# Router weights in pieces, a second token tile with its own buffers, tile-wise norms, and a power in the last norm

**Profiler page.** How to read it: one execution, slowest core, us unless ns; L and a number is a source line. 1 busy time by engine, 2 the same in 40 slices (tenths; PEclk the granted TensorE clock), 3 DMA queues, 4 the chain that set the end, 5 groups by cost and what they waited for, 6 DMA issues and landing times.

```text
span 1114.1 us, 18349 instructions
## 1 busy us (share of the span) xinstructions
PE 1070.0 (96%) x6363; PEld 760.2 (68%) x6364; DVE 618.6 (56%) x1112; ACT 543.3 (49%) x900; POOL 339.5 (30%) x279
## 2 busy tenths in 40 slices
PE   6899999999999999999999999999999999999996
PEld 6654565646566456664367666778999999998874
DVE  3557684686946869378777664332222222223776
ACT  3467775687756876668845521112233222221213
POOL 1211111111111112012533046762466665524430
PEclk9999999999999999999999999999999999999998
DMA  6345505363244633327165016563444443314433
GB/s 190 114 122 160 153 30 142 118 176 114 61 121 123 181 85 95 115 75 219 30 196 163 1 38 236 191 207 103 155 153 153 138 158 102 135 65 115 143 94 113
DMA packets 106099, 141.61 MB, mean 127 GB/s; under 512 B 12784, under 2 KB 57328, under 8 KB 106032
## 3 DMA queue, kind: packets, MB, share of 16 engines
q1 hardware_dynamic: 89808, 103.48, 31.5%
q10 hardware_dynamic: 10944, 19.93, 5.1%
q0 software_dynamic: 5280, 17.31, 4.8%
HBM read 84.59 MB, written 56.10 MB: 126 GB/s over the span
## 4 chain that ended last, share of the span: by engine, by line
PE 79%; DVE 10%; ACT 7%; issue 2%; DMA 0%; POOL 0%; ACTq 0%; SPq 0%; DVEq 0%
PE scores L584 14%; PE scores L1371 13%; PE bank L1322 12%; PE bank L1396 10%; PE bank L577 7%; PE scores L657 5%; PE bank L704 5%; ACT probs L1499 4%; PE bank L1393 4%; DVE x L1008 2%; PE scores L599 2%; PE scores L1374 2%; PE scores L490 1%; DVE key_sum L1620 1%; PE bank L1351 1%
## 5 line engine op out<-in xcount | busy, mean ns | idle before, releaser
L1499 ACT ACTIVATE probs<-scores,shift_now 128x1024 f32<-128x1024 f32 (+3 forms) x296 | 272.9, 974 | 86.0 <-PE scores L1374 44.5
L1620 DVE TENSOR_TENSOR key_sum<-key_sum,probs 128x2048 f32<-128x2048 f32 (+3 forms) x92 | 192.8, 2095 | 58.2 <-ACT probs L1499 30.5
L1371 PE MATMUL scores<-q_stack,k_stack 96*128 96x512 f32 (+3 forms) x640 | 201.6, 416 | 5.6 <-ACT probs L1499 5.6
L1371 PEld LDWEIGHTS scores<-q_stack,k_stack 96*128 96x128 f32 x640 | 111.5, 192 | 138.2 <-ACT probs L1499 72.3
L1396 PE MATMUL bank<-probs,v_sb 128*32 128x512 f32 (+3 forms) x1184 | 135.7, 530 | 0.0
L584 PE MATMUL scores<-ffn_w,xt_h 128*128 (+1 forms) x624 | 130.9, 332 | 1.9 <-DVE xt_l L907 1.7
L584 PEld LDWEIGHTS scores<-ffn_w,xt_h 128*128 128x128 f32 x624 | 102.4, 189 | 11.3 <-issue 9.2
L1101 POOL TENSOR_TENSOR ffn_w<-raw,ones 128x1408 fp32r<-128x1408 f32 (+4 forms) x36 | 72.1, 2016 | 107.8 <-PE bank L577 98.0
L913 DVE TENSOR_TENSOR ht_l<-scores,ht_h 128x256 fp32r<-128x256 f32 x39 | 16.6, 425 | 147.1 <-ACT ht_h L778 147.1
L1105 POOL TENSOR_TENSOR ffn_w<-raw,ffn_w 128x1408 fp32r<-128x1408 f32 (+3 forms) x35 | 90.5, 2594 | 2.1
L657 PE MATMUL scores<-x1T_h,ffn_w 128*128 128x512 f32 x352 | 89.9, 392 | 0.0
(11 more groups left out here) (223 smaller groups left out, 1786.4 us busy)
## 6 DMA issues: line engine op xcount, KB each, us to landing
q_stack<-turn_scratch SPq DMA_DIRECT2D x48, 256.0 KB, 3.9
k_stack<-turn_scratch SPq DMA_DIRECT2D x48, 256.0 KB, 4.1
x_sorted<-zeros SPq DMA_DIRECT2D x39, 256.0 KB, 2.9
y_sorted<-y_tile ACTq DMA_DIRECT2D x39, 256.0 KB, 2.4
x_tile<-x_sorted ACTq DMA_DIRECT2D x37, 256.0 KB, 2.7
turn_scratch<-turned_h SPq DMA_DIRECT2D x32, 256.0 KB, 2.2
turn_scratch<-turned_l SPq DMA_DIRECT2D x32, 256.0 KB, 2.1
raw<-w_gate SPq DMA_DIRECT2D x8, 704.0 KB, 5.2
```

The lines of the kernel that those rows point to most:

```text
L1371: mm = nc.tensor.matmul(scores[:, p, hh, lo:CH], k_stack[0:3 * HD, h, j * P:(j + 1) * P], q_stack[0:3 * HD, i % 2, h, lo:CH], start=True, ...
L1499: nc.scalar.activation(exponents(g, slot)[:, 2 * p:2 * p + 2, lo:CH], scores[:, p, :, lo:CH], ACT.Exp, bias=shift_now[:, p:p + 1]).then_in ...
L1620: nc.vector.tensor_tensor(key_sum[:, :, lo:CH], key_sum[:, :, lo:CH], probs[:, slot % 4, :, lo:CH], ALU.add).then_inc(sum_dve, 1)
```

**Old kernel.**

| | before |
|---|---|
| median of 3 runs | 1116.42 us (1116.12 to 1120.35) |
| profiled execution, its own time | 1115.82 us |
| its span in the trace | 1114.1 us |
| TensorE matmuls busy | 1070.0 us (96%) |
| VectorE busy | 618.6 us (56%) |
| ScalarE busy | 543.3 us (49%) |
| GpSimd busy | 339.5 us (30%) |
| mean granted TensorE clock | 0.994 of full speed |

**Computes.**

```python
def layer(x):
    x = layernorm(x + attention(x))              # 16 heads of 32, q and k of unit norm, rotary on even heads
    scores = softmax(x @ gate_w)                 # 8 experts
    topk_w, topk_idx = top_k(scores, 2)
    g = silu(x @ w_gate[e]) * (x @ w_up[e])      # for the two chosen experts e, width 352
    routed = sum(topk_w * (g @ w_down[e]))
    shared = (silu(x @ sw_gate) * (x @ sw_up)) @ sw_down     # width 704
    return layernorm(x + routed + shared)

def layernorm(x, eps=1e-5):
    return (x - mean(x)) / sqrt(var(x) + eps)
```

**Patch.** It has five parts. The last 16 steps of the router, which stood in one piece after product 4 of the first shared half, are cut in four and stand behind the additions of tiles 4 to 7; the loading of the third weight piece waits for them, behind the stores of these tiles. The second token tile gets buffers of its own for its split (`xt_second_h`, `xt_second_l`), is turned between the gate and the up product of the first, and GpSimd splits the third weight piece after the last `hid_l` of the first shared half. After attention one tile is normalised in each iteration from the sixth on, where four were normalised in one, with `rstd` and `mean_over` doubled. In the second shared half the norm of the second chunk moves from product 8 to product 9 and its application from 9 to 10, and norms stand ahead of statistics. The last norm is made for three tiles and for one, with a power of -0.5 on GpSimd in place of the steps of `dve_rsqrt`; the stores come in another order, one of them from ScalarE's queue.

```diff
+        xt_second_h = at("xt_second_h", 189440, [P, KC, P], F32R)
+        xt_second_l = at("xt_second_l", 191488, [P, KC, P], F32R)
...
+        rstd = at("rstd", 207616, [P, 2, TPC], F32)
+        mean_over = at("mean_over", 207648, [P, 2, TPC], F32)
...
             for t in range(TPC):
                 store_half(t)
+            for t in range(TPC, 2 * TPC):
+                store_half(t)
             sp.wait_ge(router_steps, R_STEPS)
             load_piece(sp, 1, 2)
-            for t in range(TPC, 2 * TPC):
-                store_half(t)
...
-            for t in range(NT):
-                if t < NT - TPC // 2:
+            for t in list(range(NT - TPC)) + [NT - 2, NT - TPC, NT - 1]:
+                if t <= NT - TPC:
                     sp.wait_ge(out_ready, t + 1)
                 else:
-                    sp.wait_ge(last_ready, t + 1 - (NT - TPC // 2))
+                    sp.wait_ge(last_ready, t + 3 - NT)
                 sp.dma_start(out_rows[t * P:(t + 1) * P, :], x1[:, t]).then_inc(out_stored, 16)
...
+            first = isinstance(j, int) and j == 0
+            if first:
+                turn_x_tile(pe, 1, half, 1)
             if is_tile(j):
-                tile_product(up_tile, slot, UP).then_inc(tile_upped, 1)
-            if has_next(j):
+                tile_product(up_tile, slot, UP, j).then_inc(tile_upped, 1)
+            if has_next(j) and not first:
                 turn_x_tile(pe, j + 1, half, 1 - odd)
...
-                if t % 4 == 1 and 4 < t < NT:
-                    act_norm(act, t // 4 - 1, lambda i: x_of(TPC * (t // 4 - 1) + i), x1_ready)
+                s = t - NORM_LAG
+                if 0 <= s < NT - TPC:
+                    act_norm(act, s // TPC, lambda i: x_of(s - s % TPC + i), x1_ready, [s % TPC])
...
-            act_norm(act, NC - 1, lambda i: x1[:, TPC * (NC - 1) + i], out_ready, TPC // 2)
+            act.wait_ge(last_steps, TPC + 3)
+            for i in range(TPC // 2):
+                t = NT - TPC + i
+                nc.scalar.activation(x1[:, t], x1[:, t], ACT.Identity, bias=last_over[:, i:i + 1], scale=last_rstd[:, i:i + 1]).then_inc(out_ready, 1)
+            act.wait_ge(out_ready, NT - TPC // 2)
+            act.dma_start(out_rows[(NT - TPC // 2 - 1) * P:(NT - TPC // 2) * P, :], x1[:, NT - TPC // 2 - 1]).then_inc(out_stored, 16)
...
-            if not isinstance(i, int) or i:
+            if not isinstance(i, int) or i > 1:
                 act.wait_ge(tile_upped, i)
+            elif i:
+                act.wait_ge(down_done, NT)
             else:
                 act.wait_ge(hid_low, 3 * NC)
-            nc.scalar.copy(xt_h[:], xt_ps.rearrange("p (k n) -> p k n", k=KC)).then_inc(xt_high, 1)
+            nc.scalar.copy(xt_of(i)[0][:], xt_ps.rearrange("p (k n) -> p k n", k=KC)).then_inc(xt_high, 1)
...
-            if c:
-
-                nc.vector.wait_ge(x1_ready, min(TPC * c, NT))
-            if c > NC:
-                nc.vector.wait_ge(out_ready, TPC * (c - NC))
-            dve_rsqrt(rstd[:], ln_work[:], var_eps[:], ln_steps, n + 5)
+            if c > 1:
+
+                nc.vector.wait_ge(x1_ready, min(TPC * (c - 1), NT))
+            if c > NC + 1:
+                nc.vector.wait_ge(out_ready, TPC * (c - 1 - NC))
+            dve_rsqrt(rstd[:, c % 2], ln_work[:], var_eps[:], ln_steps, n + 5)
...
+        NORM_LAG = 5
...
-        NORM_AT = [5, 8, 10]
-        APPLY_AT = [5, 9, 11]
+        NORM_AT = [5, 9, 10]
+        APPLY_AT = [5, 10, 11]
...
-            final_norm(dve, NC - 1)
-
-            dve.wait_ge(ln_ready, 2 * NC)
+
+            first = slice(0, TPC - 1)
+            dve.wait_ge(last_powered, 1)
+            nc.vector.scalar_tensor_tensor(last_over[:, first], moments[:, first, 0], -1.0, last_rstd[:, first], ALU.mult, ALU.mult).then_inc(last_steps, 1)
             for i in range(TPC // 2, TPC):
                 t = NT - TPC + i
-                nc.vector.tensor_scalar(x1[:, t], x1[:, t], moments[:, i, 0:1], rstd[:, i:i + 1],
+                dve.wait_ge(last_powered, 1 if i < TPC - 1 else 2)
+                nc.vector.tensor_scalar(x1[:, t], x1[:, t], moments[:, i, 0:1], last_rstd[:, i:i + 1],
                                         ALU.subtract, ALU.mult).then_inc(last_ready, 1)
+
+        def last_deviations(dve, tt):
...
+            tiles = [tt] if tt == TPC - 1 else range(TPC - 1)
...
+            for i in tiles:
+                nc.vector.bn_aggr(moments[:, i], stats[:, i]).then_inc(last_steps, 1)
...
+            nc.vector.tensor_scalar(last_var[:, part], moments[:, part, 1], LN_EPS, None, ALU.add).then_inc(last_steps, 1)
+
+        def pool_last(pool, n):
...
+            nc.gpsimd.tensor_tensor(last_rstd[:, part], last_var[:, part], minus_half[:].broadcast_to([P, TPC - 1 if n == 0 else 1]),
+                                    ALU.pow).then_inc(last_powered, 1)
...
+                        if 3 * c + hc in NORM_AT:
+                            final_norm(dve, NORM_AT.index(3 * c + hc))
                         if 3 * c + hc in STATS_AT:
                             dve_stats(dve, STATS_AT.index(3 * c + hc))
-                        if 3 * c + hc in NORM_AT:
-                            final_norm(dve, NORM_AT.index(3 * c + hc))
...
                             nc.vector.bn_stats(stats[:, tt], x1[:, t]).then_inc(ln_steps, 1)
+                            if tt >= TPC - 2:
+                                last_deviations(dve, tt)
+                    if half == 0 and n in WEIGHTS_AFTER:
+                        router(dve, 3 + WEIGHTS_AFTER.index(n))
...
-        ROUTER_AT = [2, 2, 3, 4]
+        ROUTER_AT = [2, 2, 3]
+        WEIGHTS_AFTER = [TPC, TPC + 1, TPC + 2, TPC + 3]
...
+            pool.wait_ge(hid_low, 3 * NC)
             split_piece(pool, 1, 2)
-            pool.wait_ge(hid_low, 3 * NC)
             pool.wait_ge(down_done, NT)
             pool.dma_start(x_tile[1][:], xs_dram[P:2 * P, :]).then_inc(xs_first_loaded[1], 16)
```

More of the change, by code:

```diff
@@ L274, in build @@
         var_eps = at("var_eps", 207488, [P, TPC], F32)
-        rstd = at("rstd", 207520, [P, TPC], F32)
-        mean_over = at("mean_over", 207584, [P, TPC], F32)
+        rstd = at("rstd", 207616, [P, 2, TPC], F32)
+        mean_over = at("mean_over", 207648, [P, 2, TPC], F32)
         ln_work = at("ln_work", 207552, [P, TPC], F32)
+        minus_half = at("minus_half", 207680, [P, 1], F32)
+        last_var = at("last_var", 207712, [P, TPC], F32)
+        last_rstd = at("last_rstd", 207744, [P, TPC], F32)
+        last_over = at("last_over", 207776, [P, TPC], F32)
         place_int = at("place_int", 210784, [P, TOPK, NT], I32)
@@ L319, in build @@
         numbers_loaded = sem("numbers_loaded")
+        half_made, last_steps, last_powered = sem("half_made"), sem("last_steps"), sem("last_powered")
         out_ready, last_ready, out_stored = sem("out_ready"), sem("last_ready"), sem("out_stored")
@@ L535, in pe_tile @@
                 pe.wait_ge(xt_low, 1)
-                tile_product(gate_tile, slot, GATE).then_inc(tile_gated, 1)
+                tile_product(gate_tile, slot, GATE, j).then_inc(tile_gated, 1)
             elif is_tile(j):
@@ L579, in pe_tile_down, with xt_of, tile_product @@
             mm.then_inc(tile_done, 1)
-        def tile_product(to, slot, first):
-            for m, (xs, low) in enumerate(((xt_h, 0), (xt_l, 0), (xt_h, 1))):
+        def xt_of(i):
+            return (xt_second_h, xt_second_l) if isinstance(i, int) and i == 1 else (xt_h, xt_l)
+        def tile_product(to, slot, first, j):
+            high, low_part = xt_of(j)
+            for m, (xs, low) in enumerate(((high, 0), (low_part, 0), (high, 1))):
                 for k in range(KC):
@@ L787, in act_tile, with act_norm @@
                 act.dma_start(ys_dram[bass.ds((j - 1) * P, P), :], y_tile[:, 1 - odd]).then_inc(ys_stored[1 - odd], 16)
-        def act_norm(act, c, src, done, tiles=TPC):
+        def act_norm(act, c, src, done, tiles=range(TPC)):
             act.wait_ge(ln_ready, c + 1 if done is x1_ready else NC + c + 1)
-            for i in range(tiles):
-                nc.scalar.activation(x1[:, TPC * c + i], src(i), ACT.Identity, bias=mean_over[:, i:i + 1], scale=rstd[:, i:i + 1]).then_inc(done, 1)
+            for i in tiles:
+                nc.scalar.activation(x1[:, TPC * c + i], src(i), ACT.Identity, bias=mean_over[:, c % 2, i:i + 1], scale=rstd[:, c % 2, i:i + 1]).then_inc(done, 1)
         def act_x1T(act, s):
@@ L839, in layernorm @@
             nc.vector.wait_ge(ln_steps, n + 5)
-            if c:
-                nc.vector.wait_ge(x1_ready, min(TPC * c, NT))
-            if c > NC:
-                nc.vector.wait_ge(out_ready, TPC * (c - NC))
-            dve_rsqrt(rstd[:], ln_work[:], var_eps[:], ln_steps, n + 5)
-            nc.vector.scalar_tensor_tensor(mean_over[:], moments[:, :, 0], -1.0, rstd[:], ALU.mult, ALU.mult).then_inc(ln_ready, 1)
+            if c > 1:
[3 more added lines that the diff above has]
```

(46 more changed lines are left out.)

**After the run.** About level: a run takes 0.35% less time than it did.

The changed kernel takes 1113.19 us (median of 20 runs, 1111.5 to 1118.2); the kernel before, timed beside it, 1117.18 us (1114.23 to 1120.66). The ratio is 0.9965, 95% interval 0.9954 to 0.9976: faster by about 3.9 us, where 9.3 were forecast and the range ended at 1112.5. The profiled execution is one of the slower ones: its own time is 1116.38 us, beside 1115.82 for that of the kernel before. So its stages are read one by one, against those of further traces.

A forecast was written before the change was run, and what follows sets the result against it. With TensorE busy 96% of the span, only its idle time, slowed stretches and the end could be won: 2.5 + 3.9 + 1.0 - 1.1 + 3.0 = 9.3 us, so 1107 us; predicted 1107.5, range 1103.5 to 1112.5.

The forecast's parts named there:

- One normalised tile an iteration of the output projection wins 2.5 us: Output projection: ScalarE's four-tile bursts delay the copy the next product awaits; up to 2.2 us at three places, counted 2.5.
- The router's last steps in four pieces win 3.9 us: First shared half: moving 16 router steps off VectorE removes a 2.41 us wait and a low-clock stretch; 3.9 us won.
- GpSimd's later split of the third weight piece wins 1.0 us: End of first shared half: the split starts after the last hid_l, no longer stretching it; the 1.02 us wait goes.
- Buffers of its own for the second token tile, and its earlier turn, count nothing: Second token tile: its 1.66 us split wait gives way to waits for its load and a multiplication; counted as nothing.
- The norm moved by one product in the second shared half loses 1.1 us: Second shared half: 2.0 us won, but 3.1 given back before the last two products, where VectorE lacks slack; loss 1.1.
- With a power on GpSimd and other stores the end is 3 us shorter: Kernel's end: fewer small steps and three tiles ready before the last let the stores end 3 us earlier.

**Why the prediction was wrong.**

The change made the kernel faster by 3.9 us (ratio 0.9965), not by 9.3. The main cause is the second token tile's load: it was forecast to cost nothing, and it took most of what the stages ahead of it had won back. With the change, this load is issued while eight reloads of 256 KB, the stored sums of the shared expert's first half, fill the DMA engines; it takes 5.8 us to land instead of 3.0, TensorE waits 4.0 us for it and then works for some microseconds at the lower clock level. From the first gate product to the first down product it is 17.0 us instead of 10.9; of these 6.1 us some 3.2 are waits (4.01 and 0.88 us, less the 1.66 us of before), and the rest, some 2.8, is an estimate of what the lower clock cost. With the reloads held back until the tile has landed, and nothing else altered, this stage takes 12.3 us, and the kernel 0.9916 of the time before, a gain of 9.4 us: so this one order costs 4.7 us in the one trace of each kernel and 5.5 us by the ratios (0.9965 - 0.9916, of 1117; 2.8 to 8.2 by the ends of the intervals).

That 9.4 us come so close to the 9.3 of the forecast's sum is chance. With the reloads held back, too, the projection wins 4.1 us and not 2.5, the end 1.3 and not 3.0, the 1.0 us of the split is not won, and the stage of the second tile still costs 1.4 us.

Step by step:

- *One normalised tile an iteration of the output projection wins 2.5 us.* The mechanism was right, the size too small: the projection takes 56.3 us instead of 60.4, and 56.4 with this part alone. The forecast left out what the clock gives back. Between 580 and 600 us, where a wait of 1.92 us stood behind the first burst of ScalarE, the granted clock was 0.91 before and 1.00 after. Two more traces have the old loop and its wait of 1.9 us: with the router's part alone the clock was 1.00 and the projection took 58.8 us, with the second tile's part alone they were 0.91 and 60.4 us. So of the 4.1 us some 2.5 are the bursts, as forecast, and some 1.6 the clock, which fell behind this wait in two of three traces. The times of the tile-wise norm alone show 2.7 us (0.9976): in its trace 1.6 us went again in the next stage, where the clock was low for longer behind the router's wait (90.0 us instead of 88.4).
- *The router's last steps in four pieces win 3.9 us.* Right at its place (88.4 us become 84.2; without this part the stage took 88.4, 89.9 and 90.0 us in three traces), wrong as a term of the sum, which took for granted that what is won on TensorE reaches the end. Alone, this part gives a ratio of 0.9995: TensorE then waits 2.06 us for the first token tile, which GpSimd's scatter and not TensorE sets free, and the clock falls behind this wait (0.72 over six microseconds). Beside the tile-wise norm the collision is smaller (0.96 us), since that norm brings the scatter forward too: its load was issued at 712.5 us instead of 715.7.
- *GpSimd's later split of the third weight piece wins 1.0 us.* `hid_l` fell from 2.11 to 0.69 us and the wait of 1.02 us went, as forecast. But one of 0.96 us for the first tile's load stands in its place, and in the trace of the changed kernel the clock fell behind that (0.72 over six microseconds), so the stage took 21.0 us and not 18.6; in two other traces with this order it took 19.5 and 19.1 us at a full clock. With the second tile's part alone, where TensorE came later and no wait for the first tile stood, it took 18.3 us: there the 1.0 us was won. A side effect was missed too: the load of the next `w_down` and the reloads stand in the queue of SyncE behind this split (it ends at 724.0 us, the reloads are issued from 725.1 on), and so they run into the second tile's load.
- *Buffers of its own for the second token tile, and its earlier turn, count nothing.* This is the step that failed: a term put at zero that measured 6.1 us. The forecast foresaw a wait for the load and one for the multiplication, and let them cancel the 1.66 us won. The second was of the expected kind (0.88 us). With a landing of 3.0 us, as before, the first would have been 1.2 us (issued at 727.35, gate product done at 729.2); it was 4.0 us, since the load now starts 5.8 us sooner, among the reloads, and the slower clock came on top. The part on the second tile alone, on the kernel before, makes that slower (1.0019), and taken out of the changed kernel it makes it faster (0.9941, against 0.9965; the intervals touch).
- *The norm moved by one product in the second shared half loses 1.1 us.* The place of both terms was right, the size of the second was not: the wait of 2.02 us is gone, but the waits for `hid_l` grew by 2.3 us (0.59 become 0.92 and 1.94) and not by 3.1, and with two smaller ones all waits of TensorE in this half add up to 3.4 us before and after. What is left is the clock. With the norm moved, the half took 101.4, 100.5 and 101.1 us in three traces; with the norm at its old place 100.0 us in three traces, and 101.4 and 101.6 in two where the clock fell behind the wait. The times show no cost: with the norm back at its old place and nothing else altered the ratio is 0.9961, against 0.9965.
- *With a power on GpSimd and other stores the end is 3 us shorter.* The stores do start some 3 us earlier. What was left out is that GpSimd, idle at the end before, now closes the program: its queue drains for 6.30 us from the last power on. In the four traces that have this power the end takes 8.5 us, in the four without it 9.8 to 9.9 us. The span ends 2.0 us behind SyncE's wait for the stores, where it was 0.4; without these 1.6 us the end would be the forecast 3.0 us shorter, which is an estimate from these rows. That the drain sets the end is read from the traces; no run took it away, and none has the last norm's part alone.

The Trainium skill states in "DMA: Bandwidth & Descriptors", section "Issuing engines are not separate DMA queues", that transfers started by ScalarE, SyncE or GpSimd end up on the same 16 DMA engines and interleave there. The traces agree: the second tile's load, from GpSimd's queue, landed in 3.0 us when the reloads of SyncE's queue were through, in 3.7 when they were held back, and in 5.8 among them. It also states in "GPSIMD Engine Reference", section "Specifications", that GpSimd shares its SBUF interfaces with VectorE, with contention for VectorE instructions with two SBUF inputs. The traces agree here too: `hid_l`, with both inputs in SBUF, took 0.69 us alone and 2.11 to 3.65 us beside GpSimd's split, while the product `silu`, one of whose inputs is in PSUM, took 0.69 us beside it.

**What to carry to other kernels.**

Before a gain on the busiest engine is added to a sum, follow it to the next thing that this engine takes from someone else, and ask whether that comes earlier too; here the scatter and the loads behind it did not. Where a small load releases the critical engine, look at what the other queues issue in the microseconds around it, and at what those issues wait for: a bulk reload that no one needs for some 290 us can be held back by one wait, which here was worth some 5 us. A last instruction on an engine that had been idle at the end can bring its own closing time with it.

**What the runs showed of the hardware.**

- GpSimd's closing drain took 6303 ns in each of the four traces in which its last instruction was a power of 128x1 elements of 0.79 us, and it ran to within 0.2 us of the end of the span. Where its last instructions were indirect loads, it took 8.6 to 9.9 us and was over 32 to 35 us before the end.
- The same wait of TensorE, 2.02 us at the same place of the program, was followed by a granted clock of 1.00 in one trace and by 0.72 over the next six microseconds in another. After waits of 4.0 and 3.5 us for the second tile the clock fell too, after one of 3.4 us, with the second tile's part alone, it did not. Short waits did it too: behind one of 0.96 us for the first tile the granted clock was 0.72 over six microseconds, behind one of 1.06 us at the same place in another trace 1.00. Part of the spread of these kernels, 6.4 us between the fastest and the slowest run of the kernel before and 6.7 for the changed one, may come from that; no run separates it.
- The split of one weight piece on GpSimd stretched one 128x512 subtraction on VectorE from 0.69 to 3.65 us, in the trace with the tile-wise norm alone.
